# Two exponentials on ScalarE instead of a cast and a subtraction on two engines

### Which function is being tuned?

```python
x = _layernorm(x + _L0_attn_ref(x, W_qkv, W_out))       # causal, 16 heads of 32
x = _layernorm(x + _L0_xattn_ref(x, ctx, ctx, gamma))   # cross, 8 heads, 64 features each
x = _layernorm(x + _L0_ffn_ref(x, ...))
x = _layernorm(x + _L1_attn_ref(x, ...))                # rotary, 16 heads of 32, 180 of 512 keys kept
...
# inside each attention, for every batch and head:
att = softmax(scale * q @ k.T)
out = att @ v
```

### What does the change do?

Before, ScalarE wrote the exponentials in single precision, VectorE cast them to the half-precision `p_hi`, and Pool subtracted to get `p_lo`. After, ScalarE reads each score bank twice, writing `p_exp` in single precision and `p_hi` in half precision; VectorE subtracts the two to get `p_lo`; Pool does nothing for the exponentials. A score bank comes free with the second exponential, and ScalarE also waits until the value product that used the same `p_hi` buffer is done.

```diff
             def exps(c, h, j, tiles):
                 n = HU * c + h
-                act.wait_ge(lo_done, n + 1)
+                act.wait_ge(p_done, n + 1)
+                act.wait_ge(pv_done, n + 1)
                 for t in tiles:
                     kn, w = cfg.key_tiles[t], BANK - cfg.q_from[t]
                     act.wait_ge(scores_done, KT * n + t + 1)
-                    nc.scalar.activation(p_exp[j][0:kn, cfg.offset[t]:cfg.offset[t] + w],
-                                         s_banks[t % n_s][0:kn, 0:w], ACT.Exp,
-                                         scale=cfg.scale).then_inc(exp_done, 1)
+                    for dst, done in ((p_exp[j], full_done), (p_hi[j], exp_done)):
+                        nc.scalar.activation(dst[0:kn, cfg.offset[t]:cfg.offset[t] + w], s_banks[t % n_s][0:kn, 0:w],
+                                             ACT.Exp, scale=cfg.scale).then_inc(done, 1)
...
-            def split_hi(n, j):
+            def split_lo(n, j):
+                dve.wait_ge(full_done, KT * (n + 1))
                 dve.wait_ge(exp_done, KT * (n + 1) + CREDIT_S)
                 dve.wait_ge(pv_done, n + 1)
-                nc.vector.tensor_copy(p_hi[j][0:kmax, :], p_exp[j][0:kmax, :]).then_inc(hi_done, 1)
+                nc.vector.tensor_tensor(p_lo[j][0:kmax, :], p_exp[j][0:kmax, :], p_hi[j][0:kmax, :], ALU.subtract
+                                        ).then_inc(p_done, 1)
...
         @block.gpsimd
         def _(pool):
-            pool.sem_inc(lo_done, CREDIT)
             pool.sem_inc(pv_done, CREDIT)
...
-                if on(step - 2):
-                    pool.wait_ge(hi_done, HU * (step - 2) + h + 1)
-                    nc.gpsimd.tensor_tensor(p_lo[j][0:kmax, :], p_exp[j][0:kmax, :], p_hi[j][0:kmax, :],
-                                            ALU.subtract).then_inc(lo_done, 1)
```

More of the change, by code:

```diff
@@ L480, in attention @@
     neg_lo = [sb("neg_lo", P, F16, HALF * TB) for _ in range(2)]
-    scores_done, exp_done, hi_done, lo_done = (core.sem(n) for n in ("scores_done", "exp_done", "p_hi_done", "p_lo_done"))
+    scores_done, full_done, exp_done, p_done = (core.sem(n) for n in ("scores_done", "p_exp_done", "p_hi_done", "p_lo_done"))
     pv_done, r_done, o_done = (core.sem(n) for n in ("pv_done", "r_done", "o_done"))
@@ L545, in values @@
                 n = HU * u + h
-                pe.wait_ge(lo_done, n + 1 + CREDIT)
+                pe.wait_ge(p_done, n + 1 + CREDIT)
                 pe.wait_ge(o_done, n + 1)
@@ L667, in _ @@
             dve.sem_inc(o_done, CREDIT)
+            dve.sem_inc(p_done, CREDIT)
             kmax = max(cfg.key_tiles)
-            def split_hi(n, j):
+            def split_lo(n, j):
+                dve.wait_ge(full_done, KT * (n + 1))
                 dve.wait_ge(exp_done, KT * (n + 1) + CREDIT_S)
                 dve.wait_ge(pv_done, n + 1)
-                nc.vector.tensor_copy(p_hi[j][0:kmax, :], p_exp[j][0:kmax, :]).then_inc(hi_done, 1)
+                nc.vector.tensor_tensor(p_lo[j][0:kmax, :], p_exp[j][0:kmax, :], p_hi[j][0:kmax, :], ALU.subtract
+                                        ).then_inc(p_done, 1)
             def normalise(u, h, j):
@@ L708, in slot @@
                 if on(c):
-                    split_hi(HU * c + h, j)
+                    split_lo(HU * c + h, j)
             def end_half(step, half):
@@ L747, in _ @@
         def _(pool):
-            pool.sem_inc(lo_done, CREDIT)
             pool.sem_inc(pv_done, CREDIT)
-            kmax = max(cfg.key_tiles)
-            def slot(step, i, j):
-                h = 2 * i + j
-                if on(step - 2):
-                    pool.wait_ge(hi_done, HU * (step - 2) + h + 1)
-                    nc.gpsimd.tensor_tensor(p_lo[j][0:kmax, :], p_exp[j][0:kmax, :], p_hi[j][0:kmax, :],
-                                            ALU.subtract).then_inc(lo_done, 1)
-                if preparing(step) and "gpsimd" in prepare:
-                    prepare["gpsimd"](pool, step, i, j)
             for step in range(U + 2):
                 aside("gpsimd")(pool, step)
[L762 to L766, removed]
+                if preparing(step) and "gpsimd" in prepare:
+                    with pool.Fori(0, HU // 2) as i:
+                        for j in range(2):
+                            prepare["gpsimd"](pool, step, i, j)
         @block.sync
```

### What does the profiler show before the change?

How to read it: one execution, slowest core, us unless ns; L and a number is a source line. 1 busy time by engine, 2 the same in 40 slices (tenths; PEclk the granted TensorE clock), 3 DMA queues, 4 the chain that set the end, 5 groups by cost and what they waited for, 6 DMA issues and landing times. The chain is left out here.

```text
span 3142.3 us, 47308 instructions
## 1 busy us (share of the span) xinstructions
PE 2352.8 (75%) x16197; PEld 1221.6 (39%) x16197; DVE 1635.2 (52%) x2900; ACT 711.6 (23%) x1181; POOL 680.0 (22%) x343
## 2 busy tenths in 40 slices
PE   4788884058832995478887359189999999999994
PEld 2455552015521443234444246134444444444442
DVE  4556565457647776556656432643444444444423
ACT  2233322113323553202112132111111111111110
POOL 2234343116620000024444412110010010110102
PEclk9899985559966997699998679599999999999997
DMA  4232110442021000111111030211010110100001
GB/s 117 78 91 65 52 35 9 158 128 62 22 93 68 0 0 26 68 55 55 42 37 32 36 125 2 80 40 40 0 40 0 40 40 0 40 0 0 0 0 53
DMA packets 109167, 144.02 MB, mean 46 GB/s; under 512 B 29041, under 2 KB 76273, under 8 KB 106481
## 3 DMA queue, kind: packets, MB, share of 16 engines
q1 hardware_dynamic: 103664, 125.52, 13.0%
q0 software_dynamic: 5376, 16.80, 1.4%
HBM read 108.38 MB, written 33.57 MB: 45 GB/s over the span
## 5 line engine op out<-in xcount | busy, mean ns | idle before, releaser
L792 PE MATMUL bank<-xt_hi,w 128*128 x2048 | 631.8, 385 | 95.8 <-POOL w L1850 95.8
L755 POOL TENSOR_TENSOR p_lo<-p_exp,p_hi 128x1280 f16<-128x1280 f32 (+2 forms) x160 | 433.0, 2706 | 657.4 <-DVE p_hi L673 657.4
L1777 DVE SCALAR_TENSOR_TENSOR inner<-bank,gelu 128x512 f32<-128x512 f32 x128 | 88.5, 692 | 594.8 <-PE bank L792 594.8
L792 PE MATMUL bank<-xt_lo,w 128*128 x1024 | 394.8, 386 | 0.0
L634 ACT ACTIVATE p_exp<-bank 128x512 f32<-128x512 f32 (+4 forms) x512 | 240.9, 517 | 544.2 <-PE bank L536 396.4
L1714 PE MATMUL bank<-w,inner_part 128*128 128x512 f16 x1536 | 342.0, 379 | 0.0
L792 PEld LDWEIGHTS bank<-xt_hi,w 128*128 128x128 f16 x2048 | 203.2, 99 | 348.3 <-issue 114.4
L1850 POOL TENSOR_TENSOR w<-code,s_lo 128x768 f16 x64 | 114.6, 1813 | 899.9 <-DVE w L1821 899.9
L692 DVE TENSOR_REDUCE top<-bank 128x1 f32<-128x512 f32 (+9 forms) x512 | 265.1, 545 | 61.9 <-PE bank L570 48.2
L1744 ACT ACTIVATE gelu<-bank 128x512 f32<-128x512 f32 x128 | 76.4, 597 | 692.6 <-PE bank L792 692.5
L1714 PEld LDWEIGHTS bank<-w,inner_part 128*128 128x128 f16 x1536 | 150.3, 98 | 181.2
(11 more groups left out here) (213 smaller groups left out, 4044.3 us busy)
## 6 DMA issues: line engine op xcount, KB each, us to landing
qk_parts_hi<-qk_part SPq DMA_DIRECT2D x32, 256.0 KB, 2.4
qk_parts_lo<-qk_part SPq DMA_DIRECT2D x32, 256.0 KB, 2.5
q_stack<-qk_parts_hi SPq DMA_DIRECT2D x64, 128.0 KB, 2.3
raw<-in_ctx_t SPq DMA_DIRECT2D x8, 1024.0 KB, 5.9
raw<-in_x_t SPq DMA_DIRECT2D x16, 256.0 KB, 4.7
k_stack<-qk_parts_hi SPq DMA_DIRECT2D x32, 128.0 KB, 2.9
q_stack<-qk_parts_lo SPq DMA_DIRECT2D x32, 128.0 KB, 2.5
x<-in_x SPq DMA_DIRECT2D x4, 1024.0 KB, 7.4
```

What stands on the lines that cost most here:

```text
L755: nc.gpsimd.tensor_tensor(p_lo[j][0:kmax, :], p_exp[j][0:kmax, :], p_hi[j][0:kmax, :], ALU.subtract).then_inc(lo_done, 1)
L792: last = nc.tensor.matmul(out, lhs(a, c), rhs(b, c), start=(c == 0 and n == 0), stop=(c == chunks - 1 and n == 2 and not more))
L1777: nc.vector.scalar_tensor_tensor(inner[n % 2][:], core.psum[2 * (n % 2) + 1][:], H_SCALE / W_SCALE, gelu[n % 2][:], ALU.mult, ALU.mult).th ...
```

### How fast was the old version?

| | |
|---|---|
| time, median of 3 runs | 3136.35 us (3127.99 to 3138.28) |
| time of the profiled execution, and its span | 3144.31 us, 3142.3 us |
| TensorE matmul busy | 2352.8 us, 75% |
| VectorE busy | 1635.2 us, 52% |
| ScalarE busy | 711.6 us, 23% |
| Pool busy | 680.0 us, 22% |
| granted TensorE clock, mean | 0.868 |

### What happened to the run time?

Slower: a run takes 0.51% more time than it did.

The changed kernel takes 3149.35 us (median of 7 runs, 3142.28 to 3159.07), against 3135.3 us for the kernel before beside it. The ratio is 1.0051, 95% interval 1.0034 to 1.0067: half a per cent slower.

A forecast was written before the change was run, and what follows sets the result against it. A ring of engines (TensorE, ScalarE, VectorE, Pool) was taken to pace each head, the value product mostly waiting for Pool. The terms -25 + 8 + 5 + 4 = -8 us gave 3128 us, 8 times in 10 between 3092 and 3162.

The forecast's parts named there:

- where TensorE waits for VectorE's maxima, the later VectorE costs another 5: At TensorE's waits for VectorE's row maxima: VectorE, carrying 96 us more work, comes later, costing 5 us.
- The price of the subtraction: VectorE's subtractions: 1.49 us for 1280 elements, 1.22 for 1024, 2.29 for 2048; 247 us in all.
- The 25 us expected back from the wait for Pool: Causal and rotary heads: the chain to the value product shortens by over 1 us, regaining about 25 of 58 us.
- The last eight heads: The last eight heads of each attention, paced by Pool before, will be paced by twice the exponentials, costing 8 us.
- The cross attention: Cross attention heads: VectorE needs 5.0 us for maxima and subtraction alone, so Pool's wait becomes VectorE's; about 4 us lost.
- VectorE as the pace of every head: Everywhere: in-order VectorE becomes the pace, half its 96 added us uncovered, less 25 regained, giving 3160 us; slower 0.28.

### Why was the prediction wrong?

The forecast was 3128 us and slightly faster; 3149.35 us is inside its range of 3092 to 3162 and on the other side, for which it gave a chance of 0.28.

**The main cause.** In the rotary attention, the last of the three, VectorE's subtraction of exponentials stands ahead of the negated row maxima at the end of each half block (four heads). At 12 of 14 such ends it runs while Pool subtracts the query and key parts, so that it takes 2.07 us where the cast before took 0.68. TensorE may go on to the next head's maxima only after the negation has released their banks; it waited 22.0 us in all for this release instead of 4.3, and then ran more of the next product at 1.2 GHz. The rotary attention grew from 356.7 to 376.1 us, while the cross one shrank by 7.5 us, the causal one stayed about even and the rest of the span shrank by 9.6. With only the negation put ahead of that subtraction, in the rotary attention, the changed kernel took 3114.54 us, 0.74% less than the kernel before; with only about 1.0 us of delay put ahead of the negation, the kernel before took 3163.04 us, 0.96% more.

**The step that failed** was the term "where TensorE waits for VectorE's maxima, the later VectorE costs another 5" us. VectorE was the right engine, but neither the wait nor the size was right. In the rotary attention the wait for the maxima at a half block's end hardly grew (21.7 us, then 22.5); the one that grew comes one step later, for the release behind the negated maxima, by 17.7 us there alone. That wait had a second price which the sum lacked, the clock: putting the negation first gave back 36.5 us of that attention, 16.4 idle and 20.1 in which TensorE was busy with the same products. The Trainium skill, "TensorE: Matmul & The Clock Gate", section "HAM oscillation — how this bites in real kernels", tells of a wait on DMA before each tile of a product, after which the tile starts at the half clock. The trace agrees, with waits on VectorE: after idle stretches of 1.66 and 1.64 us, five microseconds of product ran at a granted clock of 0.50. With the 1.66 us wait but only 0.37 us in place of the second, in the kernel before, the clock fell too and came back within the product.

**The price of the subtraction** was taken from rows in which Pool was idle: 1.22 us for 1024 columns. In the rotary attention it was 1.53 on average, 2.07 in 24 of the 64 heads. Freeing Pool of the exponentials moved its other work forward in time, onto VectorE's subtraction. Before, Pool did the exponentials first and so came to the query and key parts later: at one end of a half block in the trace of the kernel before it began them at 1415.07 us, after the cast of 1412.23. With Pool made to wait for VectorE, every subtraction took 1.2 us and the kernel 3129.16 us against 3134.32 for the kernel before.

**The 25 us expected back from the wait for Pool** were in themselves too few: that wait fell from 57.8 to 9.5 us. But the gain was lost again. In the causal attention 32.6 us of waiting for Pool became 1.6 for VectorE, and TensorE now waits 21.0 us for score banks that the second exponential holds, and 11.4 instead of 2.0 for the release at the half block's end. With both exponentials kept and the subtraction moved to Pool, the bank wait stayed (22.3 us) and the causal attention still fell to 367.5 us from 386.0, so the bank wait is not the whole of it. How much of the causal gain each of these ate was not isolated.

**The last eight heads** of each attention, expected to cost 8 us since ScalarE would pace them, gained about 12. From the first to the last of their eight normalisations the rotary attention took 20.2 us before (1734.89 to 1755.10 us in the trace) and 16.5 after (1744.21 to 1760.72), the cross attention 39.0 (856.93 to 895.92) and 31.5 (852.88 to 884.38), the causal one 24.3 (476.01 to 500.30) and 23.3 (476.16 to 499.41).

**The cross attention**, expected to lose 4 us to VectorE, gained 7.5 us, all of it in these last eight heads; up to them it took 155.9 us before and 157.4 after. VectorE's busy time went from 98.2 to 113.4 us in a stretch of 140 us, and it was not yet the pace: over the attention TensorE's waits for Pool's low part (27.3 us) became 7.7 us for VectorE's and 5.2 for the release.

**VectorE as the pace of every head**, named as the strongest way to the other side at 3160 us, is not what happened. The time came out 11 us below its figure, but for another reason. VectorE's busy time in the rotary attention is 261 us of 376 in the changed kernel, 251 of 340 with the negation first, and 242 of 353 with Pool made to wait; the least busy of the three is not the fastest, so where the work stands in VectorE's stream mattered more than how much it is.

### What carries over to other kernels?

An operation that moves to an engine which runs its stream in order is priced by what stands behind it, not by its own time alone: look for the instruction behind which another engine waits, at block ends above all, and put the new work behind that one. Idle time of TensorE at the ends of half blocks cost 1.4 to 2.2 times itself in three experiments here (23.4 us for 16.8, 20.5 for 12.4, 36.5 for 16.4), since the products after it also ran at a lower mean clock; read the busy time of the same products before and after, not the idle time alone. When an engine is relieved, look at what it will do earlier and whose instruction that will meet.

### What did the hardware show that was not expected?

VectorE's subtraction with both inputs in SBUF took 1.22 us alone and 2.07 us when a Pool subtraction of 1.15 us had begun 0.17 us before it. VectorE's cast of 128x512, one input in SBUF, took 0.43 us in the kernel before and 2.05 to 2.28 us when a Pool subtraction of 2.1 us was under way. In both the longer time shows as the duration of VectorE's instruction, and not as a wait in the profile, so it is found only by comparing the same shape in two places. The exponential of a bank costs the same in half precision as in single precision, 531 ns against 528.
